# Four layer normalisations of a transformer block: from VectorE's subtract and multiply to ScalarE's scale and bias

## The chip, the cores and the metric

The kernel runs on one core of a Trainium2 chip. The metric is the device time of one execution in microseconds (us). The core has TensorE (PE; PEld is its weight load), VectorE (DVE), ScalarE (ACT), GpSimd (POOL) and SyncE (SP, which here issues DMAs). Each engine takes its instructions strictly in the order in which they were written; engines wait for each other through semaphores.

## The reference

The block works on x of 32 batches x 256 rows x 128 columns, in f32. Each normalisation is over the 128 columns of a row.

```
h  = layernorm(x) * (1 + ca) + sa              # normalisation a
x  = x + ga * linear_attention(h)              # softmax(hWq), softmax(hWk) over rows, hWv, Wo
h  = layernorm(x) * (1 + cb) + sb              # normalisation b
xn = layernorm(h) * g1 + b1                    # normalisation c
x3 = h + softmax_attention(xn, 16 heads of 8) @ Wo + bo
xm = layernorm(x3) * g2 + b2                   # normalisation d
out = x + gb * (x3 + moe(xm) * coef0 + shared_mlp(xm) * coef1)   # 8 experts, top 1
```

## The kernel before, in words

A batch is two tiles of 128 rows, rows on partitions. A first part of the program is a software pipeline of 38 iterations, written out in full: iteration t works on seven stages of seven different batches (LOAD, FRONT, NORM, SPREAD, MAX, EXP, BACK, each one batch behind the one ahead of it). Each iteration has 16 slots, one per attention head, and in each slot an engine does its work for one head and then those side jobs that the tables `JOBS` and `STEPS` put into that slot. That order is fixed per engine.

Per head, PE computes the scores for the row maxima (L596) and the transposed scores (L585); DVE takes the maxima (L1069), ACT the exponentials (L847), and PE multiplies the exponentials of four heads at a time with v (L618), for which it waits until all four are done. Scores and exponentials each have two banks of PSUM, so PE may be two heads ahead of DVE and of ACT.

The side jobs share two further banks, in the order of `JOBS`, by turns: a job's matmuls may start only when the job before it on its bank has been read out. Three of these hand-overs matter here:

- bank 1: `max_T_hi` (slot 3), read out by ACT at L882, and after it `qv` (slot 4), PE's L634;
- bank 0: `moe_in_T` (slot 13), read out by ACT at L942, and after it `qk` (slot 14), PE's L677, read out by ACT at L921 (two instructions);
- bank 0 again: `x_T` (slot 0 of the next iteration), PE's transposes of the rows that normalisation a wrote (L574).

A normalisation has these steps: DVE takes mean and variance of the two tiles (bn_stats and bn_aggr, L1049 and L1052), POOL makes 1/sqrt(variance + eps) (L1374, L1376), and DVE writes (x - mean) * rstd, one instruction of 128x128 for each tile (L1058). Normalisation d has its last step in slot 11, a in slot 14, b in slot 3 and c in slot 8. After d come PE's transposes for `moe_in_T` and a copy on POOL; after a the transposes for `x_T`; after b POOL's scaling (L1442, L1444) and then the moments for c; after c the transposes for `h_T` (slot 12, read out by ACT at L915).

POOL's other work near these steps: L1457 and L1460 (slot 9), L1453 (slot 0) and L1422 (slot 1) are elementwise instructions with two inputs in SBUF. At the start of iteration 1 POOL fills the 128x12288 array of keys with ones (L1392). Before the pipeline ACT issues seven DMAs (the last three at L839), and SP issues the loads of x (L452).

After the pipeline come the routing, the shared MLP, the experts (L971 is an ACT step there), and the last sums, which DVE and POOL share (L386, L388).

Of the kernel before, what the change touches and what calls it, by code (L numbers as in the profile page):

```python
# [32 lines left out]
P = 128  # L33
B, S, D = 32, 256, 128
TPB = S // P
# [80 lines left out]
def adaln_block(nc, x_d, c_d, wmod_d, wqkv_lin_d, wo_lin_d, bo_lin_d, vec_d, wqkv_d, bqk_d, bv_d, wo_d, bo_d,  # L116
                wlog_d, blog_d, w1_d, b1_d, w2_d, b2_d, out_d):
    with ExitStack() as ctx:
# [55 lines left out]
        rs_a, rs_b, rs_c, rs_d = (sb(f"rs_{x}", [P, TPB]) for x in "abcd")  # L174

# [111 lines left out]
        rstd_a, rstd_b, rstd_c, rstd_d = (sem(f"rstd_{x}") for x in "abcd")  # L287
        norm_a, norm_b, norm_c, norm_d = (sem(f"norm_{x}") for x in "abcd")
# [542 lines left out]
        def _(act):  # L831
# [9 lines left out]
            def iteration(t, r):  # L841
                for slot in range(HEADS):
# [27 lines left out]
                    if active(t, BACK):  # L870
                        back(t, slot)

# [3 lines left out]
            def bank_of(name):  # L876
                return work[JOB[name] % 2]

# [32 lines left out]
            def norm(t, slot):  # L911
                b = t - NORM
                if slot == SLOT["h_T"]:
                    full(act, t, "h_T")
                    free(act.activation(xnT[:], bank_of("h_T")[:, 0:S], ACT.Identity, bias=vec(LN1B), scale=vec(LN1G)),  # L915
                         "h_T")
                if slot == SLOT["qk"]:
                    full(act, t, "qk")
                    wait(act, qk_split, 4 * b)
                    for n in range(2):  # L920
                        last = act.activation(qkf[:, n, :], bank_of("qk")[:, n * S:(n + 1) * S], ACT.Identity,  # L921
                                              bias=vec(BQ + n))
# [77 lines left out]
        def _(dve):  # L1000
# [53 lines left out]
            def normalise(dst, src, mv, rs, b, rstd, norm):  # L1054

                dve.wait_ge(rstd, 2 * b + 2)
                for n in range(TPB):
                    dve.tensor_scalar(dst[:, n:n + 1, :], src(n), mv[:, n, 0:1], rs[:, n:n + 1], ALU.subtract, ALU.mult  # L1058
                                      ).then_inc(norm, 1)

            def iteration(t, r):
                for slot in range(HEADS):
# [20 lines left out]
                    if active(t, LOAD) and slot == SLOT["norm_a"]:  # L1083
                        if active(t, FRONT):
                            full(dve, t, "x_T")
                        normalise(xn, lambda n: tile(res, t, n), mv_a, rs_a, t, rstd_a, norm_a)
# [27 lines left out]
            def norm(t, slot):  # L1114
# [4 lines left out]
                if slot == SLOT["norm_b"]:  # L1119
                    normalise(h_norm, lambda n: tile(res, b, n), mv_b, rs_b, b, rstd_b, norm_b)  # L1120
# [3 lines left out]
                if slot == SLOT["norm_c"]:  # L1124
                    normalise(xc, lambda n: tile(keep, b, n), mv_c, rs_c, b, rstd_c, norm_c)
# [12 lines left out]
            def back(t, slot):  # L1138
# [10 lines left out]
                if slot == SLOT["att_out"]:  # L1149
                    full(dve, t, "att_out")  # L1150
                    dve.wait_ge(h2b_ready, b + 1)
                    wait(dve, x3_scaled, b)
                    free(dve.tensor_tensor(x3[:], bank_of("att_out")[:, 0:TPB * D].rearrange("p (n d) -> p n d", d=D),
# [4 lines left out]
                if slot == SLOT["norm_d"]:  # L1158
                    wait(dve, kept, 2 * b)
                    normalise(xm, lambda n: x3[:, n:n + 1, :], mv_d, rs_d, b, rstd_d, norm_d)  # L1160
# [185 lines left out]
        def _(pool):  # L1346
# [24 lines left out]
            def rstd(mv, rs, b, mean, ready):  # L1371

                wait_apart(pool, mean, 2 * b + 2)
# [15 lines left out]
            def iteration(t, r):  # L1389
# [14 lines left out]
                for slot in range(HEADS):  # L1404
# [19 lines left out]
                    if active(t, LOAD) and slot == SLOT["stats_a"]:  # L1424
                        rstd(mv_a, rs_a, t, mean_a, rstd_a)
# [9 lines left out]
            def norm(t, slot):  # L1435
                b = t - NORM
                if slot == SLOT["stats_b"]:
                    rstd(mv_b, rs_b, b, mean_b, rstd_b)
# [7 lines left out]
                if slot == SLOT["stats_c"]:  # L1446
                    rstd(mv_c, rs_c, b, mean_c, rstd_c)

            def back(t, slot):
# [4 lines left out]
                if slot == SLOT["stats_d"]:  # L1454
                    rstd(mv_d, rs_d, b, mean_d, rstd_d)
# [86 lines left out]
```

## Time and profile before

| | |
|---|---|
| median of 3 runs | 1125.83 us (1123.23 to 1140.67) |
| the profiled execution | 1125.16 us, its span 1123.4 us |
| busy: PE, DVE, ACT, POOL | 949.5, 853.5, 661.0, 595.9 us |
| the same as a share of the span | 85%, 76%, 59%, 53% |
| L1058, all four normalisations (busy, 256 instructions) | 45.1 (b) + 43.8 (d) + 41.6 (a) + 18.8 (c) us |
| mean granted clock of TensorE | 0.946 |

The pipeline takes about the first 800 us; the steady part of it, in which all seven stages run, lies between 120 and 706 us. A busy share over the whole span mixes this with the routing and the experts, so the rows further down are of one steady iteration, which begins with PE's first matmul of L634 and ends with the next one. In the views, "idle" in square brackets is how long an engine had nothing to run just before an instruction, and the arrow names what ended that. Instructions on one engine overlap by about 0.1 us where they follow each other closely, so the distance between two starts is what an instruction costs its engine, and is shorter than its duration.

### The profile page before, as it was taken

How to read it: one execution, taken by the hardware profiler on the slowest of the kernel's cores; microseconds unless marked ns; L12 is line 12 of the kernel's file. 1: busy time of each engine (PE TensorE's matmuls, PEld its weight loads, DVE VectorE, ACT ScalarE, POOL GpSimd, SP SyncE). 2: the span in 40 equal slices, each digit the busy share in tenths (PEclk: the TensorE clock that was granted, in tenths of full speed). 3: DMA queues.
4: the chain of work that ended last, by engine and by line, in shares of the span. 5: the costliest groups of instructions: out<-in, count | busy, mean ns of one | idle time of the engine just before them, and what ended most of it. 6: DMA issues, size and time to landing. Idle time of an engine off the chain costs nothing.

```text
span 1123.4 us, 25373 instructions
## 1 busy us (share of the span) xinstructions
PE 949.5 (85%) x7747; PEld 681.2 (61%) x7747; DVE 853.5 (76%) x2270; ACT 661.0 (59%) x1607; POOL 595.9 (53%) x1018
## 2 busy tenths in 40 slices
PE   1669998999899899989999899888699998999950
PEld 0445665666666566666666666654356777999950
DVE  7357898999899988997899898866275546677737
ACT  0235767776677666766676776755443335777730
POOL 6244665566566555655566555633207753554534
PEclk9967999999999999999999999989789999999985
DMA  5734223332332233233322332221412212222259
GB/s 124 118 92 128 82 84 93 107 83 87 93 98 82 87 101 91 82 87 91 95 83 80 100 101 73 76 73 46 126 50 70 72 57 55 67 66 68 68 133 277
DMA packets 115586, 102.50 MB, mean 91 GB/s; under 512 B 10978, under 2 KB 107436, under 8 KB 110876
## 3 DMA queue, kind: packets, MB, share of 16 engines
q1 hardware_dynamic: 101836, 87.46, 28.7%
q0 software_dynamic: 4320, 8.92, 2.3%
q10 hardware_dynamic: 9328, 4.85, 1.5%
q8 instruction: 53, 0.87, 0.3%
q14 instruction: 49, 0.40, 0.1%
HBM read 69.92 MB, written 30.48 MB: 89 GB/s over the span
## 4 chain that ended last, share of the span: by engine, by line
PE 64%; DVE 16%; ACT 7%; DMA 5%; issue 5%; SPq 2%; POOL 1%; DVEq 0%; ACTq 0%; POOLq 0%
PE bank L618 9%; PE bank L596 8%; DVE arena L1069 6%; PE bank L585 6%; PE bank L804 5%; PE bank L816 5%; PE bank L752 5%; PE bank L574 5%; PE bank L762 5%; DVE arena L1058 5%; PE bank L634 3%; PE bank L677 2%; PE bank L653 2%; ACT arena L847 2%; ACT arena L897 2%
## 5 line engine op out<-in xcount | busy, mean ns | idle before, releaser
L1069 DVE TENSOR_REDUCE arena<-bank 128x2 f32<-128x512 f32 x512 | 341.1, 680 | 84.9 <-PE bank L596 83.4
L847 ACT ACTIVATE arena<-bank 128x512 f32<-128x512 f32 x512 | 303.5, 602 | 167.5 <-PE bank L585 163.0
L596 PE MATMUL bank<-big 72*128 72x256 bf16 x1024 | 203.7, 282 | 25.1 <-DVE arena L1069 13.8
L585 PE MATMUL bank<-big 75*128 75x256 bf16 x1024 | 197.9, 275 | 2.6 <-ACT arena L847 1.5
L596 PEld LDWEIGHTS bank<-big 72*128 72x128 bf16 x1024 | 83.6, 102 | 112.5 <-DVE arena L1069 45.9
L618 PE MATMUL bank<-arena 128*32 128x256 f32 x2048 | 143.7, 400 | 0.6 <-ACT arena L847 0.4
L574 PE MATMUL bank<-ident,arena 128*128 128x128 f32 x512 | 94.7, 288 | 27.3 <-DVE arena L1058 19.8
L1492 POOL DMA_INDIRECT moe_out<-arena x71 | 71.9, 1013 | 82.9 <-DVE arena L1327 74.9
L585 PEld LDWEIGHTS bank<-big 75*128 75x128 bf16 x1024 | 99.8, 99 | 21.0 <-ACT arena L847 3.8
L980 ACT ACTIVATE arena<-bank,moe_in_T 128x128 f32<-128x128 f32 x284 | 81.3, 369 | 32.2 <-PE bank L804 32.2
L1481 POOL DMA_INDIRECT sorted_tokens<-arena x64 | 66.1, 1033 | 51.6 <-DVE arena L1258 34.8
L574 PEld LDWEIGHTS bank<-ident,arena 128*128 128x128 f32 x512 | 59.7, 146 | 45.2 <-issue 30.1
L618 PEld LDWEIGHTS bank<-arena 128*32 128x32 f32 x2048 | 55.2, 112 | 50.2 <-issue 24.9
L959 ACT ACTIVATE arena<-bank,vecs_T 128x512 f32<-128x512 f32 x64 | 43.9, 687 | 70.4 <-PE bank L752 70.3
L1374 POOL TENSOR_SCALAR rs_d<-mv_d 128x2 f32<-128x2 f32 x32 | 7.1, 220 | 133.5 <-DVE mv_d L1052 133.5
L804 PE MATMUL bank<-arena,moe_in_T 128*128 128x128 f32 x568 | 76.4, 278 | 0.7 <-ACT arena L971 0.5
L816 PE MATMUL bank<-moe_in_T,arena 128*128 128x128 f32 x568 | 74.8, 275 | 0.0
L804 PEld LDWEIGHTS bank<-arena,moe_in_T 128*128 128x128 f32 x568 | 69.0, 192 | 2.9 <-ACT arena L980 0.9
L816 PEld LDWEIGHTS bank<-moe_in_T,arena 128*128 128x128 f32 x568 | 68.9, 192 | 0.0
L762 PEld LDWEIGHTS bank<-w_shared,arena 128*128 128x128 f32 x512 | 59.5, 192 | 9.2 <-issue 6.5
L752 PE MATMUL bank<-moe_in_T,w_shared 128*128 (+1 forms) x128 | 63.4, 620 | 1.6 <-ACT arena L959 1.2
L762 PE MATMUL bank<-w_shared,arena 128*128 128x128 f32 x512 | 59.9, 275 | 0.9 <-ACT arena L959 0.8
(185 smaller groups left out, 1900.1 us busy)
## 6 DMA issues: line engine op xcount, KB each, us to landing
big<-split_qk SPq DMA_DIRECT2D x192, 192.0 KB
split_qk<-arena SPq DMA_DIRECT2D x64, 192.0 KB, 2.1
arena<-mod_rows SPq DMA_DIRECT2D x48, 128.0 KB, 3.1
arena<-sorted_tokens SPq DMA_DIRECT2D x71, 65.0 KB
res<-in_x SPq DMA_DIRECT2D x32, 128.0 KB, 2.4
arena<-mod_rows SPq DMA_DIRECT2D x64, 64.0 KB, 2.9
big<-in_w SPq DMA_DIRECT2D x16, 256.0 KB, 4.8
moe_in_T<-moe_out SPq DMA_DIRECT2D x8, 512.0 KB, 7.1
```

The costliest lines, as they stand in the source:

```text
L574: last = pe.transpose(w[0:src.shape[1], n * P:(n + 1) * P], src, ident[:])
L585: last = pe.matmul(exp_bank[h % 2][:, k * S:(k + 1) * S], k_all[0:ALL_ROWS, buf, h, k * P:(k + 1) * P], q_all[0:ALL_ROWS, buf, h, :], star ...
L596: last = pe.matmul(max_bank[h % 2][:, q * S:(q + 1) * S], q_all[0:QK_ROWS, buf, h, q * P:(q + 1) * P], k_all[0:QK_ROWS, buf, h, :], start= ...
L618: last = pe.matmul(o_bank[h // HALF][32 * j:32 * j + 32, g * S:(g + 1) * S], va[:, buf, k, h * VW:h * VW + 32], probs[:, probs_slot(ring, ...
L752: pe.matmul(bank[4 + c % 2][:], w_shared[:, c * P:(c + 1) * P], moe_in_T[:, bass.ds(g * GT * P, GT * P)], start=True, stop=True).then_inc( ...
L762: last = pe.matmul(bank[6 + n][:, m * D:(m + 1) * D], hid[:, n, c, m * P:(m + 1) * P], w_shared[:, FFN + c * P:FFN + (c + 1) * P], start=( ...
L804: last = pe.matmul(bank[2 + n][:, c * P:(c + 1) * P], staged[:, n, c * P:(c + 1) * P], tile_T[:, n, :], start=True, stop=True)
L816: last = pe.matmul(bank[6 + n % 2][:, 0:D], hid_moe[:, n, c, :], staged[:, n, FFN + c * P:FFN + (c + 1) * P], start=(c == 0), stop=(c == F ...
L847: act.activation(probs[:, probs_slot(r, slot), :], exp_bank[slot % 2][:], ACT.Exp, scale=ATT_SCALE).then_inc(exp_done, 1)
L980: act.activation(hid_moe[:, n, c, :], bank[2 + n][:, c * P:(c + 1) * P], ACT.Gelu, bias=staged[:, n, WB1 + c:WB1 + c + 1]).then_inc(moe_ge ...
L1069: dve.tensor_reduce(neg_max[:, slot // HALF, :, slot % HALF], max_bank[slot % 2][:].rearrange("p (q k) -> p q k", q=TPB), AX.X, ALU.max, n ...
L1492: pool.indirect_dma_start(moe_dram, bass.IndirectOffsetOnAxis(ap=meta_slot[:, n:n + 1], axis=0), y_out[:, n, :], None).then_inc(moe_scatte ...
```

## The change

DVE's two subtract-and-multiply instructions of each normalisation go. In their slot DVE computes one bias for each row, nm = -mean * rstd, 128x2 numbers in one `scalar_tensor_tensor` (both inputs in SBUF), as soon as POOL's rstd is there. ACT then writes x * rstd + nm, one `Identity` activation of 128x128 for each tile with scale and bias as one number per row, source and destination in SBUF. ACT does it in the slot in which DVE did: b before its copy L882, c after its copy for `lin_ctx`, d after the exponential of head 11, a after its copies L921. POOL's rstd waits also for the normalisation of the batch before.

```
-            def normalise(dst, src, mv, rs, b, rstd, norm):
+            def shift(mv, rs, nm, b, rstd, norm, ready):                       # DVE
                 dve.wait_ge(rstd, 2 * b + 2)
-                for n in range(TPB):
-                    dve.tensor_scalar(dst[:, n:n + 1, :], src(n), mv[:, n, 0:1], rs[:, n:n + 1], ALU.subtract, ALU.mult
-                                      ).then_inc(norm, 1)
+                wait(dve, norm, 2 * b)
+                dve.scalar_tensor_tensor(nm[:], mv[:, :, 0], -1.0, rs[:], ALU.mult, ALU.mult).then_inc(ready, 1)
...
+            def normalise(dst, src, rs, nm, b, ready, norm):                   # ACT
+                act.wait_ge(ready, b + 1)
+                for n in range(TPB):
+                    act.activation(dst[:, n:n + 1, :], src(n), ACT.Identity, bias=nm[:, n:n + 1],
+                                   scale=rs[:, n:n + 1]).then_inc(norm, 1)
...
+                    if active(t, LOAD) and slot == SLOT["norm_a"]:             # ACT, last in slot 14
+                        if active(t, FRONT):
+                            full(act, t, "x_T")
+                        normalise(xn, lambda n: tile(res, t, n), rs_a, nm_a, t, shift_a, norm_a)
...
+                if slot == SLOT["norm_b"]:                                     # ACT, slot 3, ahead of max_T_hi
+                    wait(act, h2_ready, b)
+                    normalise(h_norm, lambda n: tile(res, b, n), rs_b, nm_b, b, shift_b, norm_b)
+                if slot == SLOT["norm_c"]:
+                    normalise(xc, lambda n: tile(keep, b, n), rs_c, nm_c, b, shift_c, norm_c)
...
+                if slot == SLOT["norm_d"]:                                     # ACT, slot 11
+                    wait(act, kept, 2 * b)
+                    normalise(xm, lambda n: x3[:, n:n + 1, :], rs_d, nm_d, b, shift_d, norm_d)
...
-            def rstd(mv, rs, b, mean, ready):                                  # POOL
+            def rstd(mv, rs, b, mean, ready, norm):
+                wait_apart(pool, norm, 2 * b)
                 wait_apart(pool, mean, 2 * b + 2)
```

The order moves at three places. The first is ACT from head 11 to head 15 of a steady iteration; line numbers of the change are a little higher (L847 is L849 there, L915 L933, L942 L963, L921 L939, L927 L945). Before:

```order
L847 ACTIVATE arena<-bank 128x512 x2
L915 ACTIVATE arena<-bank,vecs_T 128x256
L847 ACTIVATE arena<-bank 128x512
L942 ACTIVATE arena<-bank,vecs_T 128x256
L847 ACTIVATE arena<-bank 128x512
L921 ACTIVATE arena<-bank,vecs_T 128x256 x2
L847 ACTIVATE arena<-bank 128x512
L927 ACTIVATE arena<-arena 128x2x256
```

And with the change:

```order
L849 ACTIVATE arena<-bank 128x512
L889 ACTIVATE arena<-arena,nm_d,rs_d 128x128 x2
L849 ACTIVATE arena<-bank 128x512
L933 ACTIVATE arena<-bank,vecs_T 128x256
L849 ACTIVATE arena<-bank 128x512
L963 ACTIVATE arena<-bank,vecs_T 128x256
L849 ACTIVATE arena<-bank 128x512
L939 ACTIVATE arena<-bank,vecs_T 128x256 x2
L889 ACTIVATE arena<-res,nm_a,rs_a 128x128 x2
L849 ACTIVATE arena<-bank 128x512
L945 ACTIVATE arena<-arena 128x2x256
```

Normalisation d stands between the exponentials of heads 11 and 12, and normalisation a between the copies for `qk` and the exponential of head 15.

The second place is ACT in slots 1 to 5, with L882 (L895 in the change) in the middle; L932 is L950 there, L897 is L910. Before:

```order
L932 ACTIVATE arena<-arena 128x2x256
L847 ACTIVATE arena<-bank 128x512 x2
L882 ACTIVATE max_parts<-bank 24x256
L847 ACTIVATE arena<-bank 128x512 x2
L897 ACTIVATE arena<-bank,arena 128x128 x2
```

And with the change:

```order
L950 ACTIVATE arena<-arena 128x2x256
L849 ACTIVATE arena<-bank 128x512 x2
L889 ACTIVATE arena<-res,nm_b,rs_b 128x128 x2
L895 ACTIVATE max_parts<-bank 24x256
L849 ACTIVATE arena<-bank 128x512 x2
L910 ACTIVATE arena<-bank,arena 128x128 x2
```

Normalisation b stands ahead of the copy that frees bank 1.

The third is DVE around slot 11 (L1105 reads out `lin_m`). Before, with what each row waits for:

```order
L1069 TENSOR_REDUCE arena<-bank 128x2 [waits max_full] x2
L1105 TENSOR_SCALAR arena<-bank,arena 128x128 [waits work_full0,recips]
L1058 TENSOR_SCALAR arena<-arena,mv_d,rs_d 128x128 [waits rstd_d,kept]
L1058 TENSOR_SCALAR arena<-arena,mv_d,rs_d 128x128
L1069 TENSOR_REDUCE arena<-bank 128x2 [waits max_full]
```

And with the change:

```order
L1089 TENSOR_REDUCE arena<-bank 128x2 [waits max_full] x2
L1123 TENSOR_SCALAR arena<-bank,arena 128x128 [waits work_full0,recips]
L1079 SCALAR_TENSOR_TENSOR nm_d<-mv_d,rs_d 128x2 [waits norm_d,rstd_d]
L1089 TENSOR_REDUCE arena<-bank 128x2 [waits max_full]
```

The small instruction stands where the two large ones stood, and it too waits for POOL's rstd. It is the same for a, b and c.

## Rows read from the trace of the kernel before

**Rows 1.** Windows: length; busy us of PE, PEld, DVE, ACT, POOL; TensorE's granted clock.
```profile
365.62:387.88 22.26, 20.13 (x187) 13.84 (x186) 19.90 (x55) 15.71 (x37) 13.28 (x28) 1.00 0.31 91
120.77:705.89 585.12, 529.84 (x4789) 363.35 (x4788) 518.23 (x1405) 409.27 (x963) 346.13 (x703) 0.99 0.31 90
```

**Rows 2.** Line L634: ns min/median/max; its idle time in the whole run.
```profile
L634 PE MATMUL bank<-w_qv,arena x128: 377/379/792, 31.0 to 706.0; 128*128 128x256 f32 x128
...
  ACT max_parts L882: 0.4, 1
```

**Rows 3.** The iteration in order of time, PE: start us, us, instruction.
```profile
380.40 1.04 PE L677 MATMUL bank<-arena,w_qkv 128*128 128x256 f32 x4
...
382.79 0.44 PE L574 MATMUL bank<-ident,arena 128*128 128x128 f32 x2
383.16 1.07 PE L618 MATMUL bank<-arena 128*32 128x256 f32 x16
...
387.88 1.03 PE L634 MATMUL bank<-w_qv,arena 128*128 128x256 f32 x4
```

**Rows 4.** The same iteration in order of time, ACT.
```profile
376.72 1.32 ACT L847 ACTIVATE arena<-bank 128x512 f32<-128x512 f32 x2
...
379.70 0.56 ACT L942 ACTIVATE arena<-bank,vecs_T 128x256 f32<-128x256 f32 x1
...
381.48 0.84 ACT L921 ACTIVATE arena<-bank,vecs_T 128x256 f32<-128x256 f32 x2 [0.73 <-PE bank L677]
...
386.32 1.09 ACT L847 ACTIVATE arena<-bank 128x512 f32<-128x512 f32 x2
387.28 0.36 ACT L882 ACTIVATE max_parts<-bank 24x256 bf16<-24x256 bf16 x1
```

**Rows 5.** The same iteration in order of time, DVE: normalisations d and b.
```profile
377.50 1.35 DVE L1058 TENSOR_SCALAR arena<-arena,mv_d,rs_d 128x128 f32<-128x128 f32 x2
...
387.34 1.46 DVE L1058 TENSOR_SCALAR arena<-res,mv_b,rs_b 128x128 f32<-128x128 f32 x2
```

**Rows 6.** The same iteration in order of time, POOL.
```profile
377.24 0.73 POOL L1457 TENSOR_TENSOR arena<-arena 128x256 f32<-128x256 f32 x1
...
386.88 0.72 POOL L1453 TENSOR_TENSOR arena<-keep,b_ao 128x256 f32<-128x256 f32 x1
387.56 1.15 POOL L1422 TENSOR_TENSOR arena<-arena 128x512 bf16<-128x512 f32 x1
```

**Rows 7.** Groups by line, ACT: busy us, mean ns of one, idle before.
```profile
L971 ACT ACTIVATE arena<-bank,vecs_T 128x128 f32<-128x128 f32 x71 | 33.8, 477 | 6.4 <-PE bank L795 6.4
...
L897 ACT ACTIVATE arena<-bank,arena 128x128 f32<-128x128 f32 x64 | 22.8, 365 | 11.7 <-DVE arena L1093 11.7
```

**Rows 8.** The last sums in order of time, DVE and POOL.
```profile
1097.43 1.22 DVE L388 TENSOR_TENSOR moe_in_T<-moe_in_T,res 128x1024 f32<-128x1024 f32 x1
...
1104.37 3.25 DVE L388 TENSOR_TENSOR moe_in_T<-moe_in_T,res 128x1024 f32<-128x1024 f32 x1
...
1103.33 3.20 POOL L388 TENSOR_TENSOR moe_in_T<-moe_in_T,res 128x1024 f32<-128x1024 f32 x1
```

**Rows 9.** Iterations 0 and 1 in order of time, all engines.
```profile
19.04 10.34 POOL L1392 MEMSET big<- 128x12288 bf16 x1
19.12 10.41 DVE L1058 TENSOR_SCALAR arena<-res,mv_a,rs_a 128x128 f32<-128x128 f32 x2 [1.26 <-POOL rs_a L1376]
19.88 0.53 ACTq L839 DMA_DIRECT2D w_shared<-in_b  x1
...
20.87 16.81 SPq L452 DMA_DIRECT2D res<-in_x  x1
...
29.67 0.66 PE L574 MATMUL bank<-ident,arena 128*128 128x128 f32 x2 [14.19 <-DVE arena L1058]
```

**Rows 10.** Groups of the page, PE: busy us, mean ns, idle and its enders.
```profile
L596 PE MATMUL bank<-big 72*128 72x256 bf16 x1024 | 203.7, 282 | 25.1 <-DVE arena L1069 13.8
...
L574 PE MATMUL bank<-ident,arena 128*128 128x128 f32 x512 | 94.7, 288 | 27.3 <-DVE arena L1058 19.8
```

More of the change, by code:

```diff
@@ L174, in adaln_block @@
         rs_a, rs_b, rs_c, rs_d = (sb(f"rs_{x}", [P, TPB]) for x in "abcd")
+        nm_a, nm_b, nm_c, nm_d = (sb(f"nm_{x}", [P, TPB]) for x in "abcd")
         ARENA = 11968
@@ L287, in adaln_block @@
         rstd_a, rstd_b, rstd_c, rstd_d = (sem(f"rstd_{x}") for x in "abcd")
+        shift_a, shift_b, shift_c, shift_d = (sem(f"shift_{x}") for x in "abcd")
         norm_a, norm_b, norm_c, norm_d = (sem(f"norm_{x}") for x in "abcd")
@@ L1083, in iteration @@
                     if active(t, LOAD) and slot == SLOT["norm_a"]:
-                        if active(t, FRONT):
-                            full(dve, t, "x_T")
-                        normalise(xn, lambda n: tile(res, t, n), mv_a, rs_a, t, rstd_a, norm_a)
+                        shift(mv_a, rs_a, nm_a, t, rstd_a, norm_a, shift_a)
             def front(t, slot):
@@ L1119, in norm @@
                 if slot == SLOT["norm_b"]:
-                    normalise(h_norm, lambda n: tile(res, b, n), mv_b, rs_b, b, rstd_b, norm_b)
+                    shift(mv_b, rs_b, nm_b, b, rstd_b, norm_b, shift_b)
                 if slot == SLOT["stats_c"]:
@@ L1124, in norm @@
                 if slot == SLOT["norm_c"]:
-                    normalise(xc, lambda n: tile(keep, b, n), mv_c, rs_c, b, rstd_c, norm_c)
+                    shift(mv_c, rs_c, nm_c, b, rstd_c, norm_c, shift_c)
             def spread(t, slot, buf):
@@ L1152, in back @@
                     wait(dve, x3_scaled, b)
+                    wait(dve, norm_d, 2 * b)
                     free(dve.tensor_tensor(x3[:], bank_of("att_out")[:, 0:TPB * D].rearrange("p (n d) -> p n d", d=D),
@@ L1158, in back @@
                 if slot == SLOT["norm_d"]:
-                    wait(dve, kept, 2 * b)
-                    normalise(xm, lambda n: x3[:, n:n + 1, :], mv_d, rs_d, b, rstd_d, norm_d)
+                    shift(mv_d, rs_d, nm_d, b, rstd_d, norm_d, shift_d)
                 if slot == SLOT["logits"]:
@@ L1424, in iteration @@
                     if active(t, LOAD) and slot == SLOT["stats_a"]:
-                        rstd(mv_a, rs_a, t, mean_a, rstd_a)
+                        rstd(mv_a, rs_a, t, mean_a, rstd_a, norm_a)
             def front(t, slot):
@@ L1437, in norm @@
                 if slot == SLOT["stats_b"]:
-                    rstd(mv_b, rs_b, b, mean_b, rstd_b)
+                    rstd(mv_b, rs_b, b, mean_b, rstd_b, norm_b)
                 if slot == SLOT["norm_b"]:
@@ L1446, in norm @@
                 if slot == SLOT["stats_c"]:
-                    rstd(mv_c, rs_c, b, mean_c, rstd_c)
+                    rstd(mv_c, rs_c, b, mean_c, rstd_c, norm_c)
             def back(t, slot):
@@ L1454, in back @@
                 if slot == SLOT["stats_d"]:
-                    rstd(mv_d, rs_d, b, mean_d, rstd_d)
+                    rstd(mv_d, rs_d, b, mean_d, rstd_d, norm_d)
                     wait_apart(pool, gb_loaded, 16 * b + 16)
```

## The prediction

> **What bounds the kernel now.** I read the busy time by windows first, then one iteration in order of time, engine by engine. The 26 steady iterations take 585.12 us, 22.5 each; an undisturbed one takes 22.26 us, with PE busy 20.13, DVE 19.90 and ACT only 15.71 [rows 1]. So DVE looks nearly as full as PE and ACT looks idle, and taking 4 to 5 us of L1058 from DVE in each iteration looks like a gain. But what counts is whom PE waits for, and in that respect L1058 costs little: over the whole run PE stood idle before the head scores L596 for 13.8 us until DVE's maxima, and before its transposes L574 for 19.8 us until L1058, of which 14.19 us are one wait at the very start [rows 9, 10]. That leaves at most 13.8 + 19.8 - 14.2 = 19.4 us in which a faster DVE could help PE. On the other side stand ACT's places in the order: PE waits behind ACT at L677 (for L942), at L618 (for the fourth exponential) and at L634 (for L882). Now these come just in time: L942 ends at 379.70 + 0.56 = 380.26 and L677 starts at 380.40; L882 ends at 387.64 and L634 starts at 387.88, 0.24 us later [rows 3, 4], and once in the run L634 did wait for L882 [rows 2].
>
> **The prices.** The nearest row to the new activation is L971, the same function with scale and bias per row on 128x128, 477 ns, though from PSUM [rows 7]. Two L847 in a row start (387.28 - 386.32) / 2 = 0.48 us apart and the second lasts 1.09 - 0.48 = 0.61, so neighbours overlap by 0.12 [rows 4]: a normalisation costs ACT 2 x 0.36 = 0.72 us, and its result is there after 0.36 + 0.48. Low end: L897, 365 ns with a bias alone, 0.25 apart [rows 7]; high end, 0.40, as the source is SBUF. The pair of L942's form (0.56, 0.45 apart) and L921 (0.37 apart, from 0.84 for two) are priced likewise [rows 4].
>
> The bias instruction is 128x2 and has no row of its own. What matters is whether POOL holds it up. In the last sums DVE's L388, with two inputs in SBUF as the new one has, takes 1.22 us alone, but 3.25 us beside POOL's L388; it ended at 1107.62, 1.09 us after POOL's had ended at 1106.53, thus began only then [rows 8]. I take it that the bias waits for a running POOL instruction and ends 0.05 us after it; the other end is no wait, 0.15 us for itself.
>
> **One steady iteration, step by step** (0.05 us for each semaphore):
>
> - *d.* DVE reaches the bias when it now reaches L1058, at 377.50 [rows 5]. POOL's L1457 runs until 377.24 + 0.73 = 377.97 [rows 6], so the bias is ready at 378.02 and ACT starts at 378.07. Queued behind it on ACT: head 12's exponential at 378.79 (now 376.72 + 1.32 - 0.60 = 377.44), L915 at 379.27, head 13's at 379.72, L942 at 380.20, ending at 380.76. L677, which needs its bank, moves from 380.40 to 380.82: **+0.42**.
> - *a.* L921 starts 1.08 us after L677 [rows 3, 4], at 381.90; the normalisation follows at 382.64 and 383.00 and ends at 383.48. The transposes for x_T move from 382.79 to 383.54. Head 15's exponential runs from 383.36 to 383.96, and L618, which needs it, moves from 383.16 to 384.02: **+0.86**.
> - *b.* What follows up to head 3 is bound by PE and moves along: DVE reaches the bias at 387.34 + 0.86 = 388.20 [rows 5]. POOL's chain starts behind ACT's L927 and so moves by about 0.76; L1453 then ends at 386.88 + 0.72 + 0.76 = 388.36 [rows 6], the bias at 388.41. ACT normalises from 388.46, L882 runs from 389.18 to 389.54, and L634 moves from 387.88 to 389.60: **+1.72**.
> - *c* falls into a stretch in which ACT waits for PE; its cover is PE's L618 and the scores of head 9, and were that gone it would cost its 0.72.
>
> DVE's relief is in this sum, and buys nothing: after slot 14 DVE waits for PE. So the period grows by 1.72 us, 26 x 1.72 = 44.7 us.
>
> **Ends of the pipeline.** In iteration 2 the a-pair stands ahead of L927 on the chain (+0.7); two periods with a and b but no d (+1.3 each); the first after the last L634 has d and b (+1.4): **+4.7**.
>
> **The start.** DVE's first L1058 began at 19.12, just after POOL's MEMSET (19.04, 10.34 us), and ended only with it; x_T came at 29.67 [rows 9]. The activation isn't held by it, but is behind ACT's last DMA issue, 19.88 + 0.53 = 20.41: normalised by 21.3, x_T 8.3 us earlier. The bias could be held as L1058 was; then the gain is nothing. I take it as free: where a two-input instruction was held [rows 8], POOL was reading, and a MEMSET reads nothing; a weak reason, so both ends stay in the range. The Trainium skill (SBUF — State Buffer, section "SBUF: two separate sides") says that VectorE and GpSimd lock a shared port pair for a whole instruction, and that an instruction with two SBUF inputs meets this lock only against a GpSimd instruction that reads SBUF. By that rule the bias is held in d and b and free at the start, 1169 us in all; without its last clause it would be 1175. The trace agrees where POOL reads (the 3.25 us above); no row here shows a two-input instruction beside a MEMSET. Of the 8.3 us I give back 2.5: SP's queue is held by the load L452 until 20.87 + 16.81 = 37.68 [rows 9], and the rows of scale and shift for the first normalisation b are issued behind it. **-5.8.**
>
> **The sum.** 44.7 + 4.7 - 5.8 = +43.6 us on the profiled execution's 1125.16 (its span is 1123.4, the median of the runs 1125.83, so it is a typical run): **1169 us, 3.8% slower.** Routing and experts don't change. Changes within 2% (22.5 us) can hardly be told from none.
>
> **Rivals.**
>
> - *ACT hides it and the relief counts (faster or same).* All of DVE's share in PE's waits would go, at most 19.4 us, with the start 5.8: 1100 us; with the places seen in the iteration only (about 0.4 us each), 1109. For it: ACT is free for 6.5 us of 22.26 [rows 1]. Against: the free time lies elsewhere. It decides if the pair fits ahead of L882 without moving L634; there is 0.24 us for it, and not even L897's rate (0.50) fits. Chance 0.11.
> - *The bias isn't held by POOL.* Then d is ready at 377.65, L677 moves by 0.05, L618 by 0.49, and L634 by 1.29: 33.5 + 4 - 5.8 = +32, 1157 us. Against it stands L388. Chance 0.17.
> - *A shorter activation*, 0.25 apart: six of them lie on the way, 6 x 0.11 = 0.66 less for each period: 27.6 + 3 - 5.8 = +25, 1150 us; and 1140 with the rival before. Against it stands L971's bias and scale. Chance 0.15.
> - *The bias of b misses the gap behind L1453* and waits for L1422 too, 1.15 us [rows 6]: 26 x 1.1 = 29 us more, 1198 us. L1058 got through between them: its pair took 1.46 from 387.34, to just after L1422's end at 388.71 [rows 5, 6], which lets one of the two in ahead of L1422. Chance 0.07.
>
> **Numbers.** The forecast itself has 0.50. Range: from 1140 (short activation, no hold) to 1187 (1169, plus 5.8 for a start that gains nothing, plus 6 for activations 0.40 apart, plus 6 for TensorE's clock: it is 0.99 over the steady part [rows 1], and the difference between 22.5 and 22.26 us, 26 x 0.24 = 6 us, is what its low stretches cost now; it may double). That leaves out 0.07 above and 0.11 below. Slower by over 2%, that is over 1148: nearly all of the forecast, four fifths of the unheld bias, half of the short activation, the missed gap: 0.48 + 0.14 + 0.08 + 0.07 = 0.77. Faster by over 2%: 0.04, the best of the first rival. Within: 0.19.
>
> **What would show it.** In the trace after: L634 to L634 in 24.0 us where it is 22.26; PE idle before L634 until L882 in every iteration, about 0.9 us; L677 waiting for L942, and L618 for the exponential of head 15; DVE's bias of d ending just after POOL's L1457; the activation near 0.48 us; the first x_T near 21.4 us; DVE's busy time lower by about 130 us and the kernel slower all the same. A period below 22.3 us, or an L634 that doesn't wait, would make the prediction wrong at its root; L677 on time, but L634 late, would put the error into the bias.

## The result and the profile after

The change makes the kernel slower: 1197.3 us (median of four runs, 1193.5 to 1200.2) against 1126.2 us for the kernel before on the same chip (median of four, 1123.2 to 1140.7). The ratio is 1.059 with a 95% interval of 1.053 to 1.065, formed without executions in the chip's slower state; the two medians alone give 1.063. Predicted were 1169 us and at most 1187: the sign was right, the size was not. The profiled execution took 1193.5 us, its span is 1191.8; against the profiled execution before, 1125.2 us, that is +68.4 us where the sum had +43.6.

Busy times of the whole span come from the page of the profile of after. DVE had 853.5 us before, ACT 661.0.

```profile
PE 973.9 (82%) x7747; PEld 683.6 (57%) x7747; DVE 755.7 (63%) x2142; ACT 754.7 (63%) x1863; POOL 593.7 (50%) x1018
```

DVE was relieved of 98 us, and the kernel pays 71. The view of windows shows an undisturbed iteration and the 26 steady ones (the columns are those of [rows 1], to which these two rows answer):

```profile
202.26:226.69 24.43, 20.83 (x184) 13.83 (x185) 17.13 (x50) 18.66 (x46) 13.24 (x28) 1.00 0.28 83
127.57:775.69 648.12, 554.04 (x4785) 366.08 (x4785) 445.60 (x1300) 485.25 (x1171) 344.23 (x703) 0.98 0.28 81
```

The period is 24.43 us where it was 22.25 (22.26 in the window of [rows 1]; 22.25 is what most of them have). No engine is full: PE is busy for 20.83 of 24.43 us, DVE for 17.13, ACT for 18.66. The time is in waits, and the groups of PE say whose (busy us, mean ns, idle before and what ended it):

```profile
L576 PE MATMUL bank<-ident,arena 128*128 128x128 f32 x512 | 96.5, 292 | 42.2 <-ACT arena L889 35.9 <-DVE arena L1165 2.0 <-ACT arena L854 1.0
...
L636 PE MATMUL bank<-w_qv,arena 128*128 128x256 f32 x128 | 40.7, 446 | 26.8 <-ACT max_parts L895 24.8 <-ACT arena L904 1.5 <-DVE arena L1150 0.5
L679 PE MATMUL bank<-arena,w_qkv 128*128 128x256 f32 x128 | 37.8, 420 | 7.2 <-ACT arena L963 7.2
```

L636 is L634 of before, and its wait for the copy L895 (L882) rose from 0.4 us in the run [rows 2] to 24.8, about 0.8 in each of 32 iterations. The new activation is L889; PE's transposes wait for it 35.9 us.

The iteration of that first window in order of time shows the three places: L679, the pair L576 and L620, and L636. PE (compare [rows 3]):

```profile
217.69 1.13 PE L679 MATMUL bank<-arena,w_qkv 128*128 128x256 f32 x4 [0.23 <-ACT arena L963]
...
220.51 0.44 PE L576 MATMUL bank<-ident,arena 128*128 128x128 f32 x2 [0.45 <-ACT arena L889]
221.00 1.07 PE L620 MATMUL bank<-arena 128*32 128x256 f32 x16
...
226.69 0.70 PE L636 MATMUL bank<-w_qv,arena 128*128 128x256 f32 x2 [0.82 <-ACT max_parts L895]
```

ACT (compare [rows 4]; L849 is the exponential, L963 was L942, L939 was L921):

```profile
214.89 0.88 ACT L889 ACTIVATE arena<-arena,nm_d,rs_d 128x128 f32<-128x128 f32 x2 [0.84 <-DVE nm_d L1079]
215.67 0.57 ACT L849 ACTIVATE arena<-bank 128x512 f32<-128x512 f32 x1
...
217.07 0.56 ACT L963 ACTIVATE arena<-bank,vecs_T 128x256 f32<-128x256 f32 x1
...
218.86 0.84 ACT L939 ACTIVATE arena<-bank,vecs_T 128x256 f32<-128x256 f32 x2 [0.73 <-PE bank L679]
219.59 0.87 ACT L889 ACTIVATE arena<-res,nm_a,rs_a 128x128 f32<-128x128 f32 x2
220.36 0.59 ACT L849 ACTIVATE arena<-bank 128x512 f32<-128x512 f32 x1
...
225.50 0.88 ACT L889 ACTIVATE arena<-res,nm_b,rs_b 128x128 f32<-128x128 f32 x2 [0.26 <-DVE nm_b L1079]
226.28 0.36 ACT L895 ACTIVATE max_parts<-bank 24x256 bf16<-24x256 bf16 x1
```

The exponential of head 15 ends at 220.36 + 0.59 = 220.95, and L620, which needs it, starts at 221.00, as soon as L576 is through.

And the bias instructions of d and b on DVE (compare [rows 5]), with the POOL instructions beside them (compare [rows 6]; L1476 was L1457, L1472 was L1453):

```profile
214.25 0.55 DVE L1079 SCALAR_TENSOR_TENSOR nm_d<-mv_d,rs_d 128x2 f32<-128x2 f32 x1
...
225.17 0.23 DVE L1079 SCALAR_TENSOR_TENSOR nm_b<-mv_b,rs_b 128x2 f32<-128x2 f32 x1
```

```profile
214.05 0.73 POOL L1476 TENSOR_TENSOR arena<-arena 128x256 f32<-128x256 f32 x1
...
224.66 0.73 POOL L1472 TENSOR_TENSOR arena<-keep,b_ao 128x256 f32<-128x256 f32 x1
```

Both biases end with POOL's instruction: 214.25 + 0.55 = 214.80 against 214.78, and 225.17 + 0.23 = 225.40 against 225.39. A normalisation takes ACT 0.77 to 0.78 us (219.59 to 220.36; 225.50 to 226.28).

At the start (compare [rows 9]) the first bias ran beside POOL's MEMSET:

```profile
19.04 10.34 POOL L1411 MEMSET big<- 128x12288 bf16 x1
19.11 0.16 DVE L1079 SCALAR_TENSOR_TENSOR nm_a<-mv_a,rs_a 128x2 f32<-128x2 f32 x1 [1.26 <-POOL rs_a L1395]
...
20.45 0.88 ACT L889 ACTIVATE arena<-res,nm_a,rs_a 128x128 f32<-128x128 f32 x2 [17.66 <-issue]
20.86 18.77 SPq L454 DMA_DIRECT2D res<-in_x  x1
21.47 0.66 PE L576 MATMUL bank<-ident,arena 128*128 128x128 f32 x2 [6.00 <-ACT arena L889]
```

It took 0.16 us where L1058 had taken 10.41, and the first x_T came at 21.47 instead of 29.67. But POOL's first scaling of normalisation b, which had started at 47.41 before, starts at 48.62:

```profile
48.62 0.72 POOL L1461 TENSOR_TENSOR arena<-arena 128x256 f32<-128x256 f32 x1 [12.24 <-DMA arena<-mod_rows]
```

Those rows were issued behind the 4 MB transfer of SP (20.39 us) and landed late, by the chain of waits:

```profile
40.92 7.57 DMA arena<-mod_rows
```

So the 8.2 us were lost again within two iterations.

**Where the 68.4 us lie.** Measured between the starts of L634 (L636): up to the sixth one, which opens the steady part, +6.8 us (120.8 to 127.6); the steady part +63.6 (584.5 to 648.1); all that follows -2.0. Of the steady part 26 x (24.43 - 22.25) = 56.7 are the period of undisturbed iterations; the other 6.9 are iterations with a stretch of half clock, 4 before and 8 after (below). The division is that of one profiled execution of each kernel, and so are the two counts; how they scatter from one execution to the next was not measured.

### The profile page after: what moved, and what is told of

It reads as the page before. It is cut to its first block, busy times and chain, and to the rows that moved or that the text cites. A ratio compares the mean times of both kernels' runs of the same rounds, so it can differ in the third digit from the quotient of the medians.

```text
span 1191.8 us, 25811 instructions
## 1 busy us (share of the span) xinstructions
PE 973.9 (82%) x7747; PEld 683.6 (57%) x7747; DVE 755.7 (63%) x2142; ACT 754.7 (63%) x1863; POOL 593.7 (50%) x1018
## 4 chain that ended last, share of the span: by engine, by line
PE 49%; DVE 16%; ACT 14%; issue 11%; DMA 5%; SPq 4%; POOL 1%; ACTq 0%; DVEq 0%; POOLq 0%
PE bank L620 9%; DVE arena L1089 7%; PE bank L806 5%; PE bank L818 5%; PE bank L754 5%; PE bank L764 5%; PE bank L598 4%; ACT arena L849 3%; ACT arena L889 3%; PE bank L636 3%; PE bank L679 3%; PE bank L587 2%; PE bank L655 2%; SPq L454 2%; PE bank L705 2%
## 5 line engine op out<-in xcount | busy, mean ns | idle before, releaser
L849 ACT ACTIVATE arena<-bank 128x512 f32<-128x512 f32 x512 | 300.8, 597 | 123.6 <-PE bank L587 123.0
L598 PE MATMUL bank<-big 72*128 72x256 bf16 x1024 | 202.9, 281 | 21.0 <-DVE arena L1089 12.9
L620 PE MATMUL bank<-arena 128*32 128x256 f32 x2048 | 147.7, 409 | 1.8 <-ACT arena L849 0.4
L598 PEld LDWEIGHTS bank<-big 72*128 72x128 bf16 x1024 | 86.0, 102 | 102.2 <-issue 54.0
L576 PE MATMUL bank<-ident,arena 128*128 128x128 f32 x512 | 96.5, 292 | 42.2 <-ACT arena L889 35.9
L587 PEld LDWEIGHTS bank<-big 75*128 75x128 bf16 x1024 | 96.8, 98 | 24.2 <-ACT arena L849 4.8
L576 PEld LDWEIGHTS bank<-ident,arena 128*128 128x128 f32 x512 | 58.0, 145 | 69.4 <-ACT arena L889 45.1
L620 PEld LDWEIGHTS bank<-arena 128*32 128x32 f32 x2048 | 56.2, 114 | 55.3 <-issue 24.1
L1393 POOL TENSOR_SCALAR rs_c<-mv_c 128x2 f32<-128x2 f32 x32 | 7.0, 217 | 111.8 <-DVE mv_c L1073 111.8
```

The source lines that it names most:

```text
L576: last = pe.transpose(w[0:src.shape[1], n * P:(n + 1) * P], src, ident[:])
L587: last = pe.matmul(exp_bank[h % 2][:, k * S:(k + 1) * S], k_all[0:ALL_ROWS, buf, h, k * P:(k + 1) * P], q_all[0:ALL_ROWS, buf, h, :], star ...
L598: last = pe.matmul(max_bank[h % 2][:, q * S:(q + 1) * S], q_all[0:QK_ROWS, buf, h, q * P:(q + 1) * P], k_all[0:QK_ROWS, buf, h, :], start= ...
L620: last = pe.matmul(o_bank[h // HALF][32 * j:32 * j + 32, g * S:(g + 1) * S], va[:, buf, k, h * VW:h * VW + 32], probs[:, probs_slot(ring, ...
L849: act.activation(probs[:, probs_slot(r, slot), :], exp_bank[slot % 2][:], ACT.Exp, scale=ATT_SCALE).then_inc(exp_done, 1)
```

## The experiments

Some columns need words. "Period" is the distance of two starts of L634 (L636 or L633 in the kernels made from the change) in iterations at full clock; "half clock" counts those of the 26 steady iterations that hold a stretch at 1.2 GHz. "First" and "sixth" are the starts of L634 in us. Times are medians of 2 to 10 runs for after and from qkT_timed on, but a single run for the eight rows from only_a to qkT_late. The kernel before ran again beside them: 1123.8 us beside the four only_ kernels, 1130.2 beside b_behind to qkT_late, 1129.2 beside clear_act and all_moved_q, 1128.2 beside the other four.

| kernel | period | half clock | first | sixth | time |
|---|---|---|---|---|---|
| before | 22.25 | 4 | 31.0 | 120.8 | 1126.2 |
| after | 24.43 | 8 | 22.9 | 127.6 | 1197.3 |
| only_a | 22.78 | 5 | 22.9 | 127.8 | 1149.0 |
| only_b | 23.47 | 8 | 31.0 | 126.2 | 1172.7 |
| only_c | 22.32 | 20 | 31.1 | 124.4 | 1157.9 |
| only_d | 22.58 | 13 | 31.0 | 122.1 | 1151.3 |
| b_behind | 23.35 | 8 | 22.9 | 121.8 | 1156.0 |
| res_late | 24.03 | 6 | 22.9 | 122.8 | 1176.7 |
| clear_late | 24.43 | 7 | 22.9 | 123.6 | 1191.0 |
| qkT_late | 21.54 | 0 | 31.0 | 118.0 | 1098.4 |
| qkT_timed (the same) | 21.54 | 0 | 31.0 | 118.0 | 1106.3 |
| after_qkT | 23.73 | 0 | 22.9 | 123.4 | 1158.8 |
| all_moved | 22.24 | 0 | 22.9 | 121.8 | 1116.8 |
| first_a | 21.6 | 0 | 22.9 | 116.8 | 1105.8 |
| clear_act | 21.6 | 0 | 22.9 | 117.8 | 1104.2 |
| all_moved_q | 22.23 | 0 | 22.9 | 119.0 | 1117.3 |

### One normalisation at a time

Four kernels put one normalisation each on ACT and leave the other three on DVE as before. For b, against the change (the others likewise):

```
-                    normalise(xn, lambda n: tile(res, t, n), rs_a, nm_a, t, shift_a, norm_a)      # ACT, and so c and d
...
-                        shift(mv_a, rs_a, nm_a, t, rstd_a, norm_a, shift_a)                       # DVE, and so c and d
+                        normalise(xn, lambda n: tile(res, t, n), mv_a, rs_a, t, rstd_a, norm_a)
```

> Only normalisation a runs on ScalarE, with its bias on VectorE; b, c and d stay on VectorE. Theory 1 (places in ScalarE's order): the a-pair delays only the exponential of head 15, so the L618 of the last four heads starts about 0.45 us late; the period grows from 22.25 to about 22.7 us, some 12 us in all. Rival (ScalarE's load: each of the four pairs costs the same quarter of the 2.18 us): 22.8 us. Rival (VectorE's bias, held by GpSimd, is what costs): 22.25 us, since no GpSimd instruction runs when the bias of a is computed. The first transposes for x_T come near 21.5 us, as in the change.

> Only normalisation b runs on ScalarE. Theory 1: the b-pair and its wait stand ahead of the copy that frees bank 1, so L634 starts about 1.1 us late in every iteration: period 23.3 us, some 29 us in all, and the idle time of TensorE before L634 is 0.8 us or more an iteration. Rival (load): 22.8 us. Rival (bias): 22.4 us, for the 0.1 to 0.2 us that the bias of b is held.

> Only normalisation c runs on ScalarE. Theory 1: it falls into a stretch in which ScalarE has nothing else to do and nobody waits: period 22.25 us, time within 3 us of before. Rival (load): 22.8 us, 14 us more. Rival (bias): no change, as the bias of c isn't held.

> Only normalisation d runs on ScalarE. Theory 1: it pushes the exponentials of heads 12 and 13 and L942 back, so L677 starts about 0.55 us late and everything behind it: period 22.8 us, some 14 us in all, with TensorE idle before L677 by about 0.25 us an iteration. Rival (load): the same 22.8 us. Rival (bias): 22.6 us or more, as this bias is held longest. The four periods' growths add up to the change's 2.18 us in theory 1; in the rival (bias) b and d alone make it.

The period grew by 0.53 (a), 1.22 (b), 0.07 (c) and 0.33 (d), 2.15 us together, where all four at once cost 2.18. ACT gets the same 0.8 us of work from each, so a load on ACT as such can't be what costs: the places do, and they add up. Nor can it be the bias, for a's isn't held and costs 0.53. d came out lower than expected, 0.33 instead of 0.55.

The whole times were above what was expected in all four: 25 us over the kernel before for a (expected 12), 49 for b (29), 34 for c (within 3) and 28 for d (14). The excess lies in stretches of half clock and, for a and b above all, ahead of the sixth L634. c is the clearest: its undisturbed period is right, and some 25 of its 34 us are half clock. Two of its iterations by windows (columns as in [rows 1]):

```profile
216.67:239.00 22.33, 20.16 (x187) 13.78 (x186) 19.55 (x54) 16.56 (x39) 13.31 (x28) 1.00 0.32 90
401.25:425.14 23.89, 21.71 (x186) 14.50 (x185) 19.55 (x54) 16.56 (x39) 13.32 (x28) 0.93 0.29 84
```

The same instructions, 1.56 us more, all of it in PE, at a mean clock of 0.93; 20 of 26 iterations are like the second. In after, one such stretch looks like this, PE first, then the window with the granted clock:

```profile
256.49 0.41 PE L647 MATMUL bank<-ident,arena 128*128 128x128 f32 x2 [1.38 <-ACT arena L915]
```

```profile
258.00:261.00 3.00, 3.00 (x20) 2.15 (x24) 0.97 (x5) 1.56 (x5) 0.15 (x1) 0.50 0.47 153
```

TensorE had been idle for 1.38 us before the transposes for `qk_T`, which wait for the exponential of the keys, and ran at half clock (0.50, the level of 1.2 GHz) from 258.0 on, though without a pause by then. Every such stretch of the steady part, in every kernel, begins 5.4 to 7.3 us after the start of its iteration, behind that idle time. The idle time is there in every iteration; the stretch follows it in some only.

### Normalisation b behind the copy

```
                         take_max(t, "max_T_hi", t - EXP, 1)           # the copy L895
+                    if active(t, NORM) and slot == SLOT["norm_b"]:
+                        ...
+                        normalise(h_norm, lambda n: tile(res, b, n), rs_b, nm_b, b, shift_b, norm_b)
...
-                if slot == SLOT["norm_b"]:                                     # ahead of the copy
-                    ...
-                    normalise(h_norm, lambda n: tile(res, b, n), rs_b, nm_b, b, shift_b, norm_b)
```

> The changed kernel, with normalisation b on ScalarE behind the copy that frees bank 1 in place of ahead of it; nothing else moves. Theory 1 (places in ScalarE's order): TensorE no longer waits for that copy before the matmuls of qv (L636 in the change); its 0.8 us of idle there go, and the undisturbed period falls from 24.43 to about 23.6 us, 21 us less over the steady part. Rival (ScalarE's load, or the work that b adds to it): the period stays at 24.4 us, since the work is the same. Rival (VectorE's bias): no change either.

The period fell from 24.43 to 23.35, by 1.08 of the 1.22 that b costs and by more than the 0.8 expected. ACT at that place, in order of time:

```profile
191.03 0.36 ACT L899 ACTIVATE max_parts<-bank 24x256 bf16<-24x256 bf16 x1
191.43 0.88 ACT L893 ACTIVATE arena<-res,nm_b,rs_b 128x128 f32<-128x128 f32 x2
```

The copy (L899 here) ends at 191.39 and the normalisation (L893) starts only then. L636, which needs the copy's bank, starts at 191.64 without a wait.

### The bias of d without POOL beside it

```
-                    pool.tensor_tensor(h2b[:], x3[:], ...)            # L1476 and L1479, slot 9
+                    ...                                              # both behind the copy for the experts, slot 14
```

> The changed kernel, with GpSimd's two instructions on x3 and res (L1476 and L1479 in the change) in slot 14 behind the copy for the experts in place of slot 9; so no GpSimd instruction with SBUF inputs runs when VectorE computes the bias of d. If a running GpSimd instruction holds the bias: it takes about 0.15 us in place of 0.55, ScalarE starts d 0.4 us earlier, and the period falls by some 0.4 us, from 24.43 to 24.0 us. If the bias is not held, and 0.55 us is its own price: no change of its duration and of the period.

The bias of d by its rows (ns: lowest, median, highest), first in after, then in res_late:

```profile
L1079 DVE SCALAR_TENSOR_TENSOR nm_d<-mv_d,rs_d x32: 470/547/683, 139.6 to 884.2; 128x2 f32<-128x2 f32 x32
```

```profile
L1079 DVE SCALAR_TENSOR_TENSOR nm_d<-mv_d,rs_d x32: 147/149/161, 134.7 to 866.6; 128x2 f32<-128x2 f32 x32
```

It is 0.4 us shorter, and the period is 0.40 shorter (24.43 to 24.03). The hold by POOL is shown: with POOL's instructions out of the way, and the bias itself unchanged, it is gone, and its price is passed on in full.

### The start

```
-                    clear_slots(0, CLEAR)       # SP, 4 MB, ahead of the load of x of iteration 2
+                    clear_slots(0, CLEAR)       # SP, behind the rows of scale and shift of that iteration
```

> The changed kernel, with the large DMA that clears the sorted tokens' slots issued in iteration 2 behind the rows of scale and shift in place of ahead of the load of x. Theory (the gain at the start was lost in the DMA queue behind that clearing): GpSimd's wait of 12.2 us for those rows goes, the gap from the second to the third L636 falls from 25.8 to about 15 us, and the steady part starts near 118 us in place of 127.6. Rival (the first period's gain is lost to ScalarE's order in the filling pipeline): the gap stays above 20 us. The undisturbed period stays at 24.4 us in both.

The gap from the second to the third L636 fell from 25.8 to 16.4 us as expected, but the gaps after it grew (the next from 20.2 to 23.5), and the steady part began at 123.6 instead of 118: the transfer holds whatever stands behind it. Even the 4.0 us against the 127.6 of after can't be booked for the move. b_behind, res_late, after_qkT and all_moved left the transfer where it was, and their sixth came at 121.8 to 123.4.

The transfer itself can be followed through the profiles. Twelve of the kernels issue it at 20.4 us, before among them; it lands at 44.4 to 48.6, and POOL's scaling of the third iteration starts 0.7 to 2.3 us after that, whether the first L634 came at 22.9 or at 31.0. So this landing, and neither the MEMSET nor the order on ACT, sets that point.

### The transposes for qk_T one slot later, in the kernel before

```
-    ("qk_T", FRONT, 7), ("ctx_T", BACK, 7), ("lin_ctx", FRONT, 8), ("att_out", BACK, 8)
+    ("qk_T", FRONT, 8), ("ctx_T", BACK, 8), ("lin_ctx", FRONT, 9), ("att_out", BACK, 9)
```

> The kernel before (all four normalisations on VectorE), with the side jobs qk_T and ctx_T in slot 8 and lin_ctx and att_out in slot 9, one slot later than before, so that TensorE has a head's scores to do in the 1.4 us in which it waits for the exponential of k. If the stretches of half clock follow that idle time, they become rare or go (4 in the 26 steady iterations before), and the undisturbed period falls by about 0.4 us, from 22.25 to 21.8 us. If they have another cause, their number stays as it is or grows while the period falls all the same.

> qkT_late again, for an interval: ratio to the kernel before 0.970 to 0.980 if the one time of 1098.4 us against 1130.2 us is typical; period 21.54 us and no half-clock stretch in the steady part. If the clock falls in other executions of it, a longer period in some iterations and a time above 1110 us.

PE no longer stands idle ahead of them, and no half clock is left in the steady part; that part of qkT_timed by windows is at a clock of 1.00.

```profile
118.00:680.30 562.30, 527.95 (x4787) 355.00 (x4786) 516.38 (x1405) 409.78 (x962) 346.73 (x702) 1.00 0.32 93
```

The period is 21.54 us, 0.71 less, where 0.4 was expected. The ratio to the kernel before is 0.984 (0.979 to 0.989): faster, but whether by 2% stays unclear. That is less than the single first run had promised, and just outside the 0.970 to 0.980 expected.

### The change on that base, and with all three moves

> The change with the transposes for qk_T and ctx_T one slot later (as in qkT_late, which was made from the kernel before and had an undisturbed period of 21.54 us and no half-clock stretch in its steady part). Theory (places in ACT's order): the cost of the change in a period does not hang on the clock, so the undisturbed period is 21.54 + 2.18 = 23.7 us; the half-clock stretches follow TensorE's idle time ahead of qk_T's transposes and go with it, 0 to 2 in 26 iterations; time about 1155 to 1162 us. Rival (the change is dear because it brings the clock down): without the stretches most of the cost goes, period below 22.6 us, time below 1135 us.

> The change with all three moves: qk_T and ctx_T one slot later, normalisation b behind the copy L895, POOL's L1476 and L1479 out of slot 9. Theory (places): the gains add up, 21.54 + 2.18 - 1.08 (b_behind) - 0.40 (res_late) = 22.24 us a period, so still 0.7 us over qkT_late; no stretches; time about 1115 to 1124 us, within 2% of the kernel before. Rival (VectorE's relief is worth something once ACT's places are mended): period below 21.54 us, time below 1098 us.

The steady parts by windows, after_qkT and all_moved:

```profile
123.38:740.70 617.32, 545.94 (x4785) 354.51 (x4785) 445.94 (x1300) 486.36 (x1171) 344.32 (x703) 1.00 0.30 85
```

```profile
121.75:700.60 578.85, 530.91 (x4787) 357.43 (x4786) 440.91 (x1301) 485.20 (x1171) 343.56 (x702) 1.00 0.32 91
```

Both came out as the theory of places has it: 23.73 (21.54 + 2.18 = 23.72) and 22.24 (forecast 22.24), and the times, 1158.8 and 1116.8 us, lie in the ranges expected. At a clock of 1.00 the change costs 23.73 - 21.54 = 2.19 us a period, as much as it cost with the half-clock stretches around it; so these aren't how a period grows. after_qkT also bears on the half clock: PE is busy for 88% of its steady part (545.94 of 617.32 us), less than the 91% of the kernel before [rows 1], and still no stretch came. So a busier PE isn't what sets qkT_late apart. With its three moves, all_moved takes 0.990 (0.987 to 0.994) of the time of the kernel before, the same within 2%. It stays 0.70 us a period and 10 us in all behind qkT_timed: with 75 us less work on DVE in the steady part (440.91 against 516.38), nothing came back for it.

### The first normalisation alone on ACT

```
+                    if isinstance(t, int) and t == 0 and slot == SLOT["norm_a"]:        # ACT; later batches on DVE
+                        normalise(xn, lambda n: tile(res, t, n), rs_a, nm_a, t, shift_a, norm_a)
...
+                            act.dma_start(sorted_dram[0:CLEAR * P, :]...)               # clear_act: here, not on SP
```

> qkT_late with normalisation a of the first batch alone on ACT (all others on VectorE, as before), and SP's large clearing transfer issued behind the rows of scale and shift of iteration 2. Theory (the 8.2 us at the start are won only if nothing else holds the next iterations): first L634 at 22.9 us instead of 31.0, sixth at 110 to 113 us instead of 118.0, steady part as in qkT_late, time 1090 to 1094 us. Rival (the first iterations wait for loads in any order): the sixth at 117 to 119 us, time 1097 to 1100 us.

> qkT_late with normalisation a of the first batch alone on ACT, and the 4 MB clearing transfer issued by ACT behind it instead of by SP. Theory (SP's queue is held): the load of x of iteration 2 is issued in 0.4 us instead of 17 us, first L634 at 22.9 us, third gap 18 to 20 us, sixth L634 at 110 to 112 us (qkT_late 118.0, first_a 116.8), time 1097 to 1101 us. Rival (the 16 DMA engines are full, whatever the queue): loads and the rows of scale and shift still land some 10 us late, sixth at 115 to 118 us, time 1104 to 1107 us.

> all_moved with the clearing transfer issued by ACT behind the first normalisation a. Theory (SP's queue is held): sixth L634 at 113 to 116 us (all_moved 121.8), period 22.24 us as there, time 1108 to 1111 us. Rival (the DMA engines are full): sixth at 120 to 122 us, time 1115 to 1118 us.

In all three the sixth L634 came nearer to the rival. Against the 118.0 of qkT_late, the 8.2 us won at the first L634 have shrunk to 1.2 at the sixth in first_a and to 0.2 in clear_act. all_moved_q has its sixth 2.8 us before that of all_moved, and the same time (1117.3 against 1116.8 us). The times of clear_act and all_moved_q are in the rival's ranges. That of first_a, 1105.8 us, is above both of its ranges: they were reckoned from qkT_late's single 1098.4, and qkT_timed shows 1106.3 for the same kernel. SP's queue in first_a, in order of time:

```profile
35.15 0.43 SPq L464 DMA_DIRECT2D arena<-mod_rows  x1
35.62 0.43 SPq L441 DMA_DIRECT2D sorted_tokens<-moe_in_T  x1
36.10 17.38 SPq L451 DMA_DIRECT2D res<-in_x  x1
```

The load behind the 4 MB transfer holds SP for 17.38 us, as it did for 16.81 [rows 9] and 18.77. With the transfer on ACT's queue, in clear_act, the load is issued in 0.45 us, but the rows of scale and shift issued just before it land late, by its chain of waits:

```profile
35.16 11.01 DMA arena<-mod_rows
```

Over the run such rows land in 3.1 us (median). So SP's queue is only half of it: the transfer fills the DMA engines (in clear_act their busy share is 90% or more from 33 to 47 us), and what runs beside it waits there. The Trainium skill (DMA: Bandwidth & Descriptors, section "Queues, rings and completion order") says that SP and ACT each own one ring on each of the same 16 DMA engines, and no DMA engine of their own. The trace agrees: 11.01 us where 3.1 is usual.

clear_act has 0.974 (0.964 to 0.983) of the kernel before, first_a 0.984 (0.979 to 0.988): both are faster than it, whether by 2% stays unclear, and they can't be told apart from each other or from qkT_timed.

## Why the prediction missed

| stretch | predicted | measured | miss |
|---|---|---|---|
| up to the sixth L634 | -8.3 + 5.8 = -2.5 | +6.8 | 9.3 |
| 26 undisturbed periods | 26 x 1.72 = 44.7 | 26 x 2.18 = 56.7 | 12.0 |
| half clock, steady part | 0 | +6.9 | 6.9 |
| after the steady part | +1.4 | -2.0 | -3.4 |
| sum | +43.6 | +68.4 | 24.8 |

(In the first row 5.8 is the 2.5 given back, and 0.7 of iteration 2 and two periods of 1.3, which the prediction had under the ends of the pipeline. The measured column is that of one profiled execution of each kernel.) The period has the largest miss: there the mechanism was right and the terms too small. One step was wrong outright, that of the start, and the half clock was put at nothing.

**What bounds the kernel: right.** PE waits for ACT at the three places named, in the order named, and DVE's relief bought nothing. PE's wait for the maxima, 13.8 us before [rows 10], is 12.9 after. L1058's 149 us gave way to 36.8 us of L1079, 18.1 of them d's, which is held. DVE's busy time fell by 98 us, not the 130 announced; besides the hold, some of L1058's time had overlapped with that of its neighbours and stays busy without it.

**The period: mechanism right, terms too small.** Counted from the start of the iteration, L677 moved by 0.65 us (predicted 0.42), L618 by 1.20 (0.86) and L634 by 2.18 (1.72). The 0.46 between them has these parts. A normalisation costs ACT 0.77 to 0.78 us, not 0.72, and three of them lie on the way: that is 0.16 us. The step "neighbours overlap by 0.12", taken from L847, was too much for this form. The range had 0.40 apart as its high end (6 us), and 0.38 to 0.40 is what came. The Trainium skill (ScalarE: Activation LUTs, section "What ACT_TABLE_LOAD costs") gives 186 ns + 0.833 ns for each element of a row, 93 ns more for each operand that is one number per row, and 93 ns of overlap; for 128 elements and two such operands an estimate from it is 0.48 us, 0.39 apart. The trace agrees: 0.483 to 0.488 us by group, 0.38 to 0.40 apart. Then PE restarts slowly after a new wait: the group L636 takes 1.13 us (at 202.26, by its rows) and L679 1.13, where L634 and L677 took 1.03 and 1.04 [rows 3]; that is 0.2 us and stood nowhere in the sum. The rest, about 0.1, is c's 0.07, which only_c shows where the prediction had nothing, and hundredths that weren't followed up.

**The hold of the bias: right.** d's ended with L1476 in all iterations (470 ns at the least against 149 unheld). b's ended with L1472 in 28 of 32; twice, while the pipeline filled, it missed the gap and waited for the whole of L1441 (1101 ns), but its median is 230 ns. That rival was a rare case.

**The start: half right, and wrong where it counts.** The bias is free beside the MEMSET, and x_T came 8.2 us earlier (8.3 predicted). The Trainium skill (SBUF — State Buffer, section "SBUF: two separate sides") has an instruction with two inputs in SBUF held only by a GpSimd instruction that reads SBUF. The trace agrees: 0.16 us beside the MEMSET and 0.55 beside L1476.

The step that failed is "Of the 8.3 us I give back 2.5". It saw that the rows of scale and shift are issued behind the load that holds SP, and priced that at 2.5. They were issued at 39.74 and 40.92 and landed at 48.2 and 48.5 us, just behind the 4 MB transfer, which landed at 47.7. That landing, not the MEMSET, sets when the third iteration can go on. Before, the two delays ran side by side, and taking away the shorter one showed the longer. So everything was given back; the 1.2 us more are the scatter of the transfer, which took 27.4 us from issue to landing here and 24.8 before. Together that is 5.8 + 1.2 = 7.0 of the 9.3 us. The other 2.3 lie between that scaling and the sixth L634 (79.0 us after, 73.4 before, where the sum had 3.3 more), and their cause stays open. The clock in that part isn't it alone: from the first to the sixth L634 it was 0.66 in after (sixth at 127.6), 0.62 in b_behind (121.8) and 0.97 in res_late (122.8).

**The clock: the size missed.** The range allowed that the low stretches may double, and their price did (6.0 to 12.9 us), but the forecast itself held nothing for them. That the change is what doubled them isn't shown: it is one profiled execution against one.

**The range.** Its upper end took a start that gains nothing, the 0.40 spacing and the clock, 17.8 us over the forecast. All three came at once, and more on top: 6.0 us in the periods (the restarts of PE and c), 3.5 at the start, 0.9 of half clock, less the 3.4 after the steady part, 7.0 us in all. Of the rivals, the relief of DVE (1100 to 1109 us), the bias not held (1157) and the shorter activation (1150) are refuted by these rows.

**Open.** Why the half clock follows the idle time in 4 of 26 iterations before, 8 after and 20 in only_c isn't settled: idle time and instructions are the same in an iteration with and one without, and each count is from one execution. Shown is that with the idle time gone it didn't occur in 7 profiles of 26 iterations each.

## What to carry to other kernels

An engine that is idle 40% of the time can still have no room at the place where the work is put: read what is queued behind that place, who waits for it and by how little it is in time, and price each place by itself, for the same 0.8 us cost 0.07 us in one slot and 1.22 in another. If the work has to move, put it behind the instruction that another engine waits for. Before a gain at the start is booked, ask what ends the next wait there: a large transfer issued early holds what is queued behind it and slows what runs beside it.

## What the runs showed of the hardware

- A pause of TensorE of 1.38 us amid dense work was followed by a stretch at 1.2 GHz in 4 to 20 of 26 iterations, which made those some 1.6 us longer. In 182 iterations without the pause it didn't happen. Taking the pause away, by moving four side jobs one slot later in a table, made the kernel before 0.71 us a period shorter at full clock, where each normalisation moved to ACT made it longer.
- A 128x2 instruction with two inputs in SBUF takes 0.15 us, and 0.55, in one place up to 1.10, where POOL runs an instruction that reads SBUF beside it: it ends 0.01 to 0.02 us after POOL's does. Beside a MEMSET it took 0.16.
- A DMA of 4 MB took 24 to 29 us from issue to landing. A load issued right behind it on the same queue held that queue for 16.8 to 18.9 us, and rows issued beside it from the other queue landed in 11.0 us instead of 3.1.
- After a wait of 0.2 to 0.8 us PE's next group of four matmuls of 128x256 took 0.1 us longer.
